# Segment maxima of a graph attention loop for two supertiles at a time, on 64 partitions

**Profile.** How to read it: one execution, slowest core, us unless ns; L and a number is a source line. 1 busy time by engine, 2 the same in 40 slices (tenths; PEclk the granted TensorE clock), 3 DMA queues, 4 the chain that set the end, 5 groups by cost and what they waited for, 6 DMA issues and landing times. The chain is left out here.

```text
span 3426.0 us, 84186 instructions
## 1 busy us (share of the span) xinstructions
PE 3082.6 (90%) x23119; PEld 2878.2 (84%) x23119; DVE 2736.1 (80%) x4974; ACT 1975.9 (58%) x4762; POOL 2385.2 (70%) x1997
## 2 busy tenths in 40 slices
PE   2099999999999943899999999999999999999964
PEld 1088888888888842799999999999999999999953
DVE  5366666666666643899999999999999999999953
ACT  1033333333333331788888888888888888888830
POOL 3577777777777755577777777777777777777630
PEclk9599999999999965899999999999999999999975
DMA  7599999999999962777777777777777777777721
GB/s 297 164 272 279 281 277 281 277 281 278 281 279 281 275 204 70 194 215 213 214 215 216 215 216 216 216 217 213 214 215 216 215 216 216 216 216 214 219 83 36
DMA packets 807557, 763.44 MB, mean 223 GB/s; under 512 B 399265, under 2 KB 668032, under 8 KB 806734
## 3 DMA queue, kind: packets, MB, share of 16 engines
q1 hardware_dynamic: 630826, 641.34, 62.0%
q0 software_dynamic: 56640, 87.65, 11.9%
q10 hardware_dynamic: 120030, 33.79, 4.5%
HBM read 471.62 MB, written 291.76 MB: 223 GB/s over the span
## 5 line engine op out<-in xcount | busy, mean ns | idle before, releaser
L1513 POOL DMA_INDIRECT xg<-h_tab,src_i x792 | 1133.0, 1431 | 220.5 <-issue 192.0
L809 POOL DMA_INDIRECT kv<-kv_tab,src_i x808 | 799.4, 989 | 246.1 <-issue 245.2
L1573 PE MATMUL bank<-C_hi,z_hi 128*128 128x256 f32 x4040 | 657.5, 293 | 0.1
L1573 PE MATMUL bank<-C_lo,z_hi 128*128 128x256 f32 x4040 | 603.8, 279 | 0.0
L1573 PEld LDWEIGHTS bank<-C_hi,z_hi 128*128 128x128 f32 x4040 | 530.6, 189 | 1.1 <-issue 0.3
L1573 PEld LDWEIGHTS bank<-C_lo,z_hi 128*128 128x128 f32 x4040 | 530.6, 188 | 0.0
L933 DVE TENSOR_TENSOR wsb<-bank,b 128x512 f32<-128x512 f32 x404 | 279.4, 691 | 297.4 <-PE bank L997 297.3
L1573 PE MATMUL bank<-C_hi,z_lo 128*128 128x256 f32 x3232 | 510.4, 280 | 0.0
L1625 ACT ACTIVATE z_hi<-z 128x1024 fp32r<-128x1024 f32 x404 | 426.5, 1056 | 142.1 <-PE bank L1573 137.8
L1730 DVE TENSOR_TENSOR z_lo<-z,z_hi 128x1024 fp32r<-128x1024 f32 x404 | 492.5, 1219 | 4.0 <-ACT z_hi L1625 3.9
L1523 POOL TENSOR_TENSOR kq<-kvs,q_of 128x512 f32<-128x512 f32 x202 | 261.8, 1296 | 310.8 <-DVE kvs L1751 310.8
(11 more groups left out here) (259 smaller groups left out, 5203.6 us busy)
## 6 DMA issues: line engine op xcount, KB each, us to landing
w_tab<-wsb SPq DMA_DIRECT2D x202, 512.0 KB, 3.5
sh<-sh_tab SPq DMA_DIRECT2D x404, 256.0 KB
win<-w_tab SPq DMA_DIRECT2D x202, 512.0 KB, 4.7
sum_edge<-rowt SPq DMA_DIRECT2D x202, 288.0 KB, 3.7
q_edge<-zq SPq DMA_DIRECT2D x202, 256.0 KB
qs<-q_edge SPq DMA_DIRECT2D x202, 256.0 KB
sum_edge<-rows ACTq DMA_DIRECT2D x202, 136.0 KB
qs<-q_edge SPq DMA_DIRECT2D x202, 128.0 KB
```

Source lines behind the costliest of these rows:

```text
L809: pool.indirect_dma_start(kv[b][:, q, :], None, kv0_tab, bass.IndirectOffsetOnAxis(ap=src_i[:, i * Q + q:i * Q + q + 1], axis=0))\
L1513: pool.indirect_dma_start(xg[b][:, q, :], None, h1_tab, bass.IndirectOffsetOnAxis(ap=src_i[:, i * Q + q:i * Q + q + 1], axis=0))\
L1573: ins = nc.tensor.matmul(bank[6 + q // 2][:, (q % 2) * 2 * O1:(q % 2 + 1) * 2 * O1], zt[b % 2][:, c, e], ct[:, c, :], start=(n == 0), stop ...
```

**Timings so far.**

- time, median of 3 runs: 3428.14 us (3427.87 to 3428.89)
- the profiled execution's own time: 3427.73 us
- its span in the trace: 3426.0 us
- busy: TensorE, its weight loads: 3082.6 us (90%), 2878.2 us (84%)
- busy: VectorE, ScalarE, GpSimd: 2736.1 us (80%), 1975.9 us (58%), 2385.2 us (70%)
- mean granted clock of TensorE: 0.941 of full speed
- store of the result rows (`sum_edge<-rowt`, 288 KB): x202, median 3.7 us from issue to landing

**Reference program.**

```python
k = tensor_product(x_dst, edge_sh, wk, Cqk).reshape(-1, H, DQK)   # H = 8 heads of 16
v = tensor_product(x_dst, edge_sh, wv, Cv).reshape(-1, H, DV)
attn = jnp.einsum('ehd,ehd->eh', q[edge_src], k)
amax = jax.ops.segment_max(attn, edge_src, num_segments=n)
ex = jnp.exp(attn - amax[edge_src])
denom = jax.ops.segment_sum(ex, edge_src, num_segments=n)
alpha = ex / (denom[edge_src] + 1e-16)
upd = jax.ops.segment_sum(v * alpha[..., None], edge_src, num_segments=n)
```

**Patch.** Logits of two supertiles (an even one and the next odd one) are kept side by side in one tile of 64 columns, in a tile of 128 x 128 whose other columns are zero. The transposition of the logits, both scans, the transposition back, the subtraction, the copy of the maxima and the exponential run once for the pair, in the steps where the odd supertile has its turn, on 64 partitions or 64 columns. The weighing of the values, the sums, the copies of the sums and the store come a step later than before. The masks are loaded for pairs in two buffers, `same` has eight buffers, and `va` and `rows` become one tile each with four slots. The loop's body holds eight steps (`SLOTS`) in place of four.

```diff
-            same = [sb(f"same1{b}", [P, Q, P], F32, ph) for b in range(RING)]
-            mask = [sb(f"mask{b}", [Q * H1, ML], BF16, ph) for b in range(RING)]
-            attn = [sb(f"attn{b}", [P, Q * H1], F32, ph) for b in range(2)]
-            upto_max = sb("upto_max", [Q * H1, P], F32, ph)
+            SLOTS = 2 * RING
+            same = [sb(f"same1{s}", [P, Q, P], F32, ph) for s in range(SLOTS)]
+            G1 = Q * H1
+            mask = [sb(f"mask{b}", [2 * G1, ML], BF16, ph) for b in range(2)]
+            attn = [sb(f"attn{b}", [P, P], F32, ph) for b in range(2)]
+            upto_max = sb("upto_max", [2 * G1, P], F32, ph)
...
-            va = [sb(f"va{b}", [P, Q, O1 + H1], F32, ph) for b in range(2)]
-            rows = [sb(f"rowt{b}", [P, Q, F2], F32, ph) for b in range(RING)]
+            va = sb("va", [P, RING, Q, O1 + H1], F32, ph)
+            rows = sb("rowt", [P, RING, Q, F2], F32, ph)
...
+            def pair(it, b):
+
+                return 2 * it + b // 2
+
+            def in_slots(eng, stages):
+
+                def of_ring(f):
+                    def stage(it, i, s):
+                        f(it * (SLOTS // RING) + s // RING, i, s % RING, s)
+                    return stage
+                pipelined(eng, [(of_ring(f), a) for f, a in stages], SLOTS)
...
-                    def load_mask(it, i, b):
-
-                        need(sp, seg_ready, i - RING + 1)
-                        sp.dma_start(mask[b][:, :], mask_tab[bass.ds(i * Q, Q), :].unsqueeze(1).broadcast_to([Q, H1, ML]))\
-                          .then_inc(mask_in[b], 16)
+                    def load_mask(it, i, b, s):
+                        if b % 2:
+                            return
+
+                        need(sp, seg_ready, pair(it, b) - 1)
+                        sp.dma_start(mask[b // 2][:, :], mask_tab[bass.ds(i * Q, 2 * Q), :].unsqueeze(1)
+                                     .broadcast_to([2 * Q, H1, ML])).then_inc(mask_in[b // 2], 16)
...
-                    pipelined(sp, [(load_split, 4), (load_sh_last, 4), (load_sh, 3), (load_drow, 2), (load_q, 2), (load_mask, 1), (store, -4), (load_w, 1)], RING)
+                    in_slots(sp, [(load_split, 4), (load_sh_last, 4), (load_sh, 3), (load_drow, 2), (load_q, 2), (load_mask, 1), (store, -5), (load_w, 1)])
...
-                        need(pe, below_ready, i - 1)
-                        need(pe, max_copied, i - 1)
+                        need(pe, q_taken, i)
+                        need(pe, below_ready, pair(it, b) - 1 + b % 2)
+                        need(pe, max_copied, pair(it, b) - 1 + b % 2)
...
-                        nc.tensor.transpose(bank[SHARED][0:Q * H1, 0:P], attn[b % 2][:, :], ident[:, :]).then_inc(attn_mm, 1)
-
-                    def turn_max(it, i, b):
-                        pe.wait_ge(seg_ready, i + 1)
+                        nc.tensor.transpose(bank[SHARED][:, 0:P], attn[b // 2][:, :], ident[:, :]).then_inc(attn_mm, 1)
+
+                    def turn_max(it, i, b, s):
+                        if b % 2 == 0:
+                            return
+                        pe.wait_ge(seg_ready, pair(it, b) + 1)
...
-                    pipelined(pe, [(turn_x, 3), (turn_max, -2), (sums, -3), (m_acc(0), 0), (spread_q, 0), (m_acc(1), 0),
-                                   (turn_logits, -1), (m_acc(2), 0), (m_acc(3), 0), (spread_sh, 3)], RING)
+                    in_slots(pe, [(turn_x, 3), (turn_max, -2), (sums, -4), (m_acc(0), 0), (spread_q, 0), (m_acc(1), 0),
+                                  (turn_logits, -1), (m_acc(2), 0), (m_acc(3), 0), (spread_sh, 3)])
...
-                    def copy_max(it, i, b):
-                        act.wait_ge(seg_mm, i + 1)
-                        act.wait_ge(below_ready, i + 1)
-
+                    def copy_max(it, i, b, s):
+                        if b % 2 == 0:
+                            return
+                        act.wait_ge(seg_mm, pair(it, b) + 1)
+                        act.wait_ge(below_ready, pair(it, b) + 1)
+
+                        need(act, rows_out[b - 1], it * 16)
                         need(act, rows_out[b], it * 16)
-                        nc.scalar.activation(rows[b][:, :, O1 + H1:F2], bank[SHARED][:, 0:Q * H1].rearrange(
-                            "p (q h) -> p q h", h=H1), ACT.Copy).then_inc(max_copied, 1)
...
+                        nc.scalar.activation(rows[:, b - 1:b + 1, :, O1 + H1:F2], bank[SHARED][:, 0:2 * G1].rearrange(
+                            "p (t q h) -> p t q h", q=Q, h=H1), ACT.Copy).then_inc(max_copied, 1)
...
-                    pipelined(act, [(hi(0), 1), (copy_max, -2), (weights, -2), (take_x, 3), (take_sums, -3), (take_q, 0),
-                                    (hi(1), 1), (hi_last, 1), (apart, 1), (build, 1)], RING)
+                    in_slots(act, [(hi(0), 1), (copy_max, -2), (weights, -2), (take_x, 3), (take_sums, -4), (take_q, 0),
+                                   (hi(1), 1), (hi_last, 1), (apart, 1), (build, 1)])
...
-                    def segment_max(it, i, b):
-                        dve.wait_ge(attn_mm, i + 1)
-                        dve.wait_ge(mask_in[b], 16 * (it + 1))
-                        dve.tensor_tensor_scan(upto_max[:, :], mask[b][:, 0:P], bank[SHARED][0:Q * H1, 0:P], -BIG,
+                    def segment_max(it, i, b, s):
+                        if b % 2 == 0:
+                            return
+                        dve.wait_ge(attn_mm, pair(it, b) + 1)
+                        dve.wait_ge(mask_in[b // 2], 16 * (it + 1))
+                        dve.tensor_tensor_scan(upto_max[:, :], mask[b // 2][:, 0:P], bank[SHARED][0:2 * G1, 0:P], -BIG,
                                                ALU.add, ALU.max).then_inc(upto_ready, 1)
...
-                        dve.tensor_tensor(below[b % 2][:, :], attn[b % 2][:, :], bank[SHARED][:, 0:Q * H1], ALU.subtract)\
+                    def subtract(it, i, b, s):
+                        if b % 2 == 0:
+                            return
+                        dve.wait_ge(seg_mm, pair(it, b) + 1)
+
+                        need(dve, exp_done, pair(it, b) - 1)
+                        dve.tensor_tensor(below[b // 2][:, :], attn[b // 2][:, 0:2 * G1], bank[SHARED][:, 0:2 * G1], ALU.subtract)\
...
-                    pipelined(dve, [(product(1), -1), (subtract, -2), (outer_spread, 2), (logits, -1), (weigh, -2), (lo(0), 1),
-                                    (outer, 2), (lo(1), 1), (lo_last, 1), (outer_last, 3), (segment_max, -1),
-                                    (product(0), 0)], RING)
+                    in_slots(dve, [(product(1), -1), (subtract, -2), (outer_spread, 2), (logits, -1), (weigh, -3), (lo(0), 1),
+                                   (outer, 2), (lo(1), 1), (lo_last, 1), (outer_last, 3), (segment_max, -1),
+                                   (product(0), 0)])
```

More of the change, by code:

```diff
@@ L1405, in gnn @@
             drow = [sb(f"drow1{b}", [P, ST], I16, ph) for b in range(2)]
-            same = [sb(f"same1{b}", [P, Q, P], F32, ph) for b in range(RING)]
-            mask = [sb(f"mask{b}", [Q * H1, ML], BF16, ph) for b in range(RING)]
-            attn = [sb(f"attn{b}", [P, Q * H1], F32, ph) for b in range(2)]
-            upto_max = sb("upto_max", [Q * H1, P], F32, ph)
+            SLOTS = 2 * RING
[4 more added lines that the diff above has]
+            upto_max = sb("upto_max", [2 * G1, P], F32, ph)
             seg_max = sb("seg_max", [P, P], F32, ph)
-            below = [sb(f"below{b}", [P, Q * H1], F32, ph) for b in range(2)]
-            va = [sb(f"va{b}", [P, Q, O1 + H1], F32, ph) for b in range(2)]
-            rows = [sb(f"rowt{b}", [P, Q, F2], F32, ph) for b in range(RING)]
+            below = [sb(f"below{b}", [P, 2 * G1], F32, ph) for b in range(2)]
+            va = sb("va", [P, RING, Q, O1 + H1], F32, ph)
+            rows = sb("rowt", [P, RING, Q, F2], F32, ph)
             z = [sb(f"z{b}", [P, 4, ST], F32, ph) for b in range(2)]
@@ L1427, in gnn @@
             drow_in = [sem(f"drow1_in{b}") for b in range(2)]
-            mask_in = [sem(f"mask_in{b}") for b in range(RING)]
+            mask_in = [sem(f"mask_in{b}") for b in range(2)]
             rows_out = [sem(f"rowt_out{b}") for b in range(RING)]
@@ L1444, in gnn @@
             SH_BANK, SHARED, SUMS = 1, 3, 4
+            assert NST % 2 == 0
+            def pair(it, b):
[6 more added lines that the diff above has]
+                pipelined(eng, [(of_ring(f), a) for f, a in stages], SLOTS)
             with nc.Block() as block:
@@ L1448, in _, with load_sh_last @@
                 def _(sp):
-                    def load_sh_last(it, i, b):
+                    def load_sh_last(it, i, b, s):
                         need(sp, z_last_ready, i - 1)
@@ L1454, in load_sh_last, with load_split @@
                               .then_inc(sh_last_in[b % 2], 16)
-                    def load_split(it, i, b):
+                    def load_split(it, i, b, s):
                         need(sp, sh_mm, i - 1)
```

(150 more changed lines are left out.)

**Effect.** The edit hardly moved the run time (-0.46%).

| | before | after |
|---|---|---|
| time, median | 3428.51 us (3427.87 to 3429.02, 4 runs) | 3412.69 us (3411.77 to 3413.05, 4 runs) |
| ratio | | 0.9954, interval 0.9936 to 0.9971 |
| span of the profiled execution | 3426.0 us | 3411.3 us |
| VectorE busy | 2736.1 us | 2683.6 us |

A forecast was written before the change was run, and what follows sets the result against it. TensorE was to bound the step once VectorE's lead was gone: 0.10 us of waiting plus 0.12 us of transpositions made 0.22 us a step, 44 us over 202 steps, so 3428 - 44 = 3384 us, range 3368 to 3408 us.

The forecast's parts named there:

- the matrix products themselves: TensorE's products in each loop step: claimed, with the later sums and eight `same` buffers, to move nothing else on TensorE.
- VectorE led before: At the transposition of the segment maxima: VectorE ends last, TensorE waits about 0.10 us a step; afterwards TensorE bounds the step.
- The sum of what TensorE gives up: TensorE's part of each loop step: waiting and half of two transpositions, together a step shorter by 0.22 us.
- 0.10 us of waiting: TensorE's weight load for transposing the segment maxima: its idle time behind the second scan goes, 0.10 us a step.
- half of the two small transpositions: TensorE's two transpositions, with loads of 0.10 and 0.14 us: half of them goes, 0.12 us a step.
- VectorE's idle time: VectorE in each loop step after the change: idle for some 0.2 us, as TensorE bounds the step.
- VectorE's whole saving: One scan pair in two, about 0.40 us a step: about 81 us if VectorE alone set the step, taken as out of reach.
- The feared wait for the store: Maxima copy waits for the result rows' store; holding the shared bank 1 us every pair loses 101 us; slower overall 0.08.

**Why the prediction was wrong.**

**The main cause.** The matrix products became slower, since the change altered the size and number of the tiles ahead of their weights, `z_hi` and `z_lo`, and so pushed these to addresses 64 bytes past a multiple of 128. The products are issued 120 ns apart, where they were 117, which is 0.14 us over the 56 products of a step and 0.14 x 202 = 28 us over the loop. With 64 unused bytes ahead of those tiles, and the change otherwise as it is, the kernel took 3381.9 us where it took 3412.69 us without them; before the change it took 3428.51 us. With those 64 bytes given to `z_hi` and `z_lo` alone it took 3384.3 us. Why such a place costs TensorE time stays open. The place of the streamed operands, `C_hi` and `C_lo`, has a part in it: with these alone moved by 64 bytes it took 3390.91 us.

**The step that failed.** The prediction said that the matrix products themselves move nothing on TensorE: 44 us were to be gained, down to 3384 us (3368 to 3408). Their instructions are indeed untouched, but not the place of their operands. That term was set to 0 without a reason from a row, and was 0.14 us a step, about two thirds of the gain. The diff showed it, though not where one would look first: by the addresses, the eight buffers of `same` move the weights by a multiple of 128 bytes, and the two masks in place of four leave the 64.

**What held.** VectorE led before and TensorE followed with a short wait for the segment maxima; both turned round. The load of the maxima waited 0.10 us for the second scan before the change, and in the odd steps after it follows the load ahead of it without a gap, while VectorE is busy for 477.62 of 500 us where it was for 486.79. The sum of what TensorE gives up, 0.10 us of waiting and 0.12 us for half of the two small transpositions, was right: with the weights well placed the step is 9.17 us, against a forecast of 9.40 - 0.22 = 9.18 us, and the time 3381.9 us, against 3384. That the sum fits so well is partly luck. Between the starts of the loads, in the mean of 106 steps before and after the change, the waiting gave 0.13 us a step and the two transpositions 0.10 us, so one term was too small and the other too large.

**VectorE's idle time** was to be some 0.2 us a step. It was 0.25 us before (13.21 of 500 us), and is 0.42 us after (22.38) and 0.30 us with the weights well placed (16.52): there VectorE's busy time has fallen by 0.29 us a step, not by the 0.40 us forecast.

**That VectorE's whole saving was out of reach** held too: with all its 0.40 us a step the gain would have been 81 us, and even with the weights well placed it is about 46 us, as far as TensorE lets the step shrink.

**The feared wait for the store** is there, but costs TensorE nothing. The prediction's strongest way to a slower kernel was that the copy of the maxima waits for the store of the result rows, which takes 5.3 us in the median to land where it took 3.7 us, and so holds up the bank of PSUM that it shares with the spread queries. In the waits of the kernel after (engine, line, waited for; us in total, times, longest) over 1000 us:

```profile
ACT q_of L1680 <- PE bank L1578: 73.3, 103, 1.1
DVE attn L1790 <- POOL kq L1540: 14.9, 80, 0.3
ACT rowt L1690 <- DMA sum_edge<-rowt: 12.6, 31, 0.7
DVE kvs L1781 <- PE bank L1591: 11.8, 54, 0.3
```

and in its timeline:

```profile
2401.42 0.41 SPq L1512 DMA_DIRECT2D sum_edge<-rowt  x1
...
2407.00 0.22 ACT L1690 ACTIVATE rowt<-bank 128x64 f32<-128x64 f32 x1 [0.34 <-DMA sum_edge<-rowt]
...
2408.67 0.98 PEld L1578 LDWEIGHTS bank<-qs,same 128*128 128x128 f32 x8
```

The copy of the maxima waited for the store in 31 of 53 cases, 0.7 us at the longest. But it has left the shared bank at 2407.22, and TensorE wants that bank for the spread queries at 2408.67, behind its first block of products; the 1.45 us between them are more than any of these waits. ScalarE in turn waits for TensorE at the next stage (73.3 us of 1000), and VectorE for a short time for GpSimd (14.9 us) and for the products (11.8 us). No wait of TensorE is in the view.

**The clock** has no part in it: the granted clock is 1.00 in the stretch before, after and with the 64 bytes.

The Trainium skill's page "SBUF — State Buffer", section "Who interferes with whom", gives TensorE two read ports, one for the streamed operand and one for the weight load, independent of each other. Taken to mean that neither can slow the other, wherever they read, it would leave the place of one operand against that of the other without effect. Here shifting the streamed operands by 64 bytes brought the products from 6.70 to 6.59 us a step with the weights still 64 bytes past a multiple of 128, and the measurement decides.

**What to carry to other kernels.**

A change of buffer counts or shapes, up or down, moves every tile that is allocated behind it; when TensorE is near its limit, compare the addresses of the matmul operands before and after, and measure the pitch of matmuls that the change does not touch. A tile whose size may change belongs behind the operands of the inner products, or a few bytes of space restore their place: here 64 bytes were worth 30.8 us, twice what the change itself gained without them. And when a saving takes the limit from one engine to the next, small losses on that next one count in full: the same misplacement cost the kernel before only 3.5 us (3430.87 against 3427.41), since TensorE still had a pause to lose.

**What was not expected of the hardware.**

The pace of products of 256 columns with float32r operands depends on where both operands start. With the weights at a multiple of 128 bytes and the streamed operand 32 bytes past one, they are 117 ns apart; with the weights 64 bytes past, 120 ns (6.57 against 6.70 us for 56); with the weights 64 and the streamed operand 96 bytes past, 117.7 ns (6.59 us). Other places were not tried, and no rule follows from three. The duration shown for a weight load does not tell it (a single one is 188 ns in the mean in both); only the distance between starts does. The sums and the spread queries, whose weights `same` stayed at multiples of 128, kept their pace: 114.8 and 112.0 ns before, 115.3 and 112.5 ns after.
